# One transpose of 36 columns for the row maxima of both query tiles, and two copies of its rows

### Which function is being tuned?

```python
q_c = (c_q @ Wq_up).reshape(b, s, N_HEADS, HEAD_DIM)      # HEAD_DIM 8, N_HEADS 128
q_r = (x @ Wq_rope).reshape(b, s, N_HEADS, ROPE)          # ROPE 64
k_c = (c_kv @ Wk_up).reshape(b, s, N_HEADS, HEAD_DIM)
v_c = (c_kv @ Wv_up).reshape(b, s, N_HEADS, HEAD_DIM)
k_r = x @ Wk_rope
scores = (jnp.einsum('bqhd,bkhd->bhqk', q_c, k_c) + jnp.einsum('bqhd,bkd->bhqk', q_r, k_r)) / scale
attn = jax.nn.softmax(scores, axis=-1)
out = jnp.einsum('bhqk,bkhd->bqhd', attn, v_c)
```

### What does the change do?

The two buffers `nmax` become two halves of 64 columns of the tile that holds the rows of b1, which gets 128 partitions instead of 32. The maxima of query tile 0 lie in columns 0 to 3 of a half, those of tile 1 in columns 32 to 35. One transpose of columns 0 to 35 puts them into rows 0 to 3 and 32 to 35 of the bank. ScalarE copies them in two operations, one for each query tile. VectorE clears the shared tile once, ahead of the heads.

```diff
-        b1rows = sb(top, "b1rows", [NF, P])
+        rows_of_b1 = sb(top, "rows_of_b1", [P, P])
+        b1rows = rows_of_b1[0:NF, :]
...
-            nmax = [sb(ml, f"nmax{i}", [P, QT, GROUP]) for i in range(2)]
+            nmax = [rows_of_b1[:, 64 * i:64 * (i + 1)].rearrange("p (t h) -> p t h", t=QT) for i in range(2)]
...
                         if g:
-                            pe.wait_ge(m_row, g)
-                        for t in range(QT):
-                            last = pe.transpose(bank[2][0:GROUP, t * P:(t + 1) * P], nmax[g % 2][:, t, :], ident[:, :])
-                        last.then_inc(nt_ready, 1)
+                            pe.wait_ge(m_row, g * QT)
+                        both = rows_of_b1[:, 64 * (g % 2):64 * (g % 2) + 32 + GROUP]
+                        pe.transpose(bank[2][0:32 + GROUP, 0:P], both, ident[:, :]).then_inc(nt_ready, 1)
...
                         if h == 0:
-                            pe.wait_ge(m_row, g + 1)
+                            pe.wait_ge(m_row, (g + 1) * QT)
...
                         act.wait_ge(nt_ready, g + 1)
-                        act.activation(qmix[g % QBUF][96:100, :, :],
-                                       bank[2][0:GROUP, 0:T].unsqueeze(1).to_broadcast([GROUP, GROUP, T]), ACT.Copy,
-                                       bias=SHIFT / RSQRT).then_inc(m_row, 1)
+                        for t in range(QT):
+                            act.activation(qmix[g % QBUF][96:100, :, t * P:(t + 1) * P],
+                                           bank[2][32 * t:32 * t + GROUP, 0:P].unsqueeze(1).to_broadcast([GROUP, GROUP, P]),
+                                           ACT.Copy, bias=SHIFT / RSQRT).then_inc(m_row, 1)
...
+                    dve.memset(rows_of_b1[:, :], 0.0).then_inc(nm_cleared, 1)
+                    dve.wait_ge(nm_cleared, 1)
                     for g in range(FIRST, NG):
                         maxima(g + 1, 0)
```

More of the change, by code:

```diff
@@ L1190, in build @@
             mx_ready, nm_ready, nt_ready, m_row = sem("mx_ready"), sem("nm_ready"), sem("nt_ready"), sem("m_row")
+            nm_cleared = sem("nm_cleared")
             st_ready, ex_ready, p_hi, p_lo = sem("st_ready"), sem("ex_ready"), sem("p_hi"), sem("p_lo")
@@ L1498, in wo_slots @@
                             pe.wait_ge(nm_ready, NG * GROUP)
-                            pe.wait_ge(m_row, NG)
+                            pe.wait_ge(m_row, NG * QT)
                         for s in range(first, end):
```

### What did one profiled run look like?

One profiled execution on the slowest core, in us unless ns is written; L12 is line 12 of the kernel. 1 busy time (PEld: TensorE's weight loads), 2 busy tenths in 40 slices (PEclk: granted clock), 3 DMA queues, 4 the chain that ended last, 5 costly groups with the idle time before them and its releaser, 6 DMA issues.

```text
span 914.4 us, 19073 instructions
## 1 busy us (share of the span) xinstructions
PE 893.6 (98%) x6877; PEld 818.1 (89%) x6877; DVE 684.2 (75%) x1090; ACT 629.2 (69%) x1097; POOL 486.4 (53%) x330
## 2 busy tenths in 40 slices
PE   8999999999999999999999999999999999999997
PEld 7997888888887899999999999987789999899997
DVE  6456766668446578888888888996978888887754
ACT  5524343565445678888888888887678787887862
POOL 0220000135443897686777867773277667376663
PEclk9999999999999999999999999999999999999999
DMA  8565766778754798655556556556143342224221
GB/s 336 210 239 184 298 253 238 278 274 312 274 194 132 218 310 258 203 186 179 193 176 203 186 178 194 175 195 220 57 139 132 144 164 113 92 94 183 94 93 47
DMA packets 80792, 174.83 MB, mean 191 GB/s; under 512 B 7728, under 2 KB 57680, under 8 KB 78160
## 3 DMA queue, kind: packets, MB, share of 16 engines
q1 hardware_dynamic: 80016, 173.63, 54.8%
q10 hardware_dynamic: 704, 0.23, 0.1%
HBM read 161.51 MB, written 11.53 MB: 189 GB/s over the span
## 4 chain that ended last, share of the span: by engine, by line
PE 84%; DVE 7%; ACT 4%; DMA 3%; issue 2%; DVEq 0%; SPq 0%; ACTq 0%
PE bank L51 20%; PE bank L53 20%; PE bank L52 20%; PE bank L1456 4%; PE bank L1427 3%; PE bank L1457 3%; PE bank L1861 2%; PE bank L579 2%; PE bank L2148 2%; PE bank L1472 2%; DMA ring<-in_ctx_dram 1%; DMA ring<-in_L_xattn_Wq_dram 1%; PE bank L337 1%; DVE runmax L2439 1%; PE bank L1107 1%
## 5 line engine op out<-in xcount | busy, mean ns | idle before, releaser
L1038 POOL TENSOR_TENSOR wl<-ring,wh 128x1024 fp32r<-128x1024 f32 x68 | 161.9, 2405 | 0.0
L51 PE MATMUL bank<-act_all,W_all 128*128 128x256 f32 (+1 forms) x512 | 153.6, 300 | 1.4 <-POOL W_all L2389 1.0
L51 PE MATMUL bank<-act_all,wh 128*128 128x256 f32 x512 | 144.4, 282 | 0.8 <-DVE qq L1667 0.8
L52 PE MATMUL bank<-act_all,wh 128*128 128x256 f32 x512 | 144.1, 282 | 0.0
L53 PE MATMUL bank<-act_all,wl 128*128 128x256 f32 x512 | 143.8, 281 | 0.0
L53 PE MATMUL bank<-act_all,W_all 128*128 128x256 f32 (+1 forms) x512 | 143.6, 280 | 0.0
L543 POOL TENSOR_TENSOR xa_WT_l<-ring,xa_WT_h 128x1024 fp32r<-128x1024 f32 x16 | 43.4, 2733 | 174.4 <-ACT xa_WT_h L538 164.5
L2389 POOL TENSOR_TENSOR W_all<-rnd,W_all 128x512 fp32r<-128x512 f32 x72 | 92.1, 1290 | 56.4 <-ACT W_all L2274 51.1
L1674 DVE TENSOR_TENSOR pl<-bank,ph 128x512 f16<-128x512 f32 x128 | 88.1, 688 | 43.0 <-ACT ph L1603 40.2
L1035 POOL CAST wh<-ring 128x1024 fp32r<-128x1024 f32 x68 | 68.8, 1041 | 68.1 <-PE bank L53 67.5
L51 PEld LDWEIGHTS bank<-act_all,W_all 128*128 128x128 f32 x512 | 96.6, 189 | 2.6 <-POOL W_all L2389 1.6
(11 more groups left out here) (279 smaller groups left out, 2606.3 us busy)
## 6 DMA issues: line engine op xcount, KB each, us to landing
ring<-in_ctx_dram SPq DMA_DIRECT2D x16, 2048.0 KB, 7.9
ring<-in_L_attn_Wq_rope_dram SPq DMA_DIRECT2D x32, 1024.0 KB, 6.4
ring<-in_L_ffn_W_dram SPq DMA_DIRECT2D x14, 2048.0 KB, 7.7
panel<-in_L_ffn_W_dram SPq DMA_DIRECT2D x48, 512.0 KB, 4.4
w1p<-in_L_ffn_W_dram SPq DMA_DIRECT2D x16, 512.0 KB, 3.9
ring<-in_L_xattn_Wq_dram SPq DMA_DIRECT2D x2, 2048.0 KB, 11.8
ring<-in_L_xattn_Wk_dram SPq DMA_DIRECT2D x2, 2048.0 KB, 7.9
ring<-in_L_attn_Wo_dram SPq DMA_DIRECT2D x4, 1024.0 KB, 5.1
```

The source lines that it names most:

```text
L51: pe.matmul(out, lh, rh, start=start, stop=False, skip_group_check=True)
L52: pe.matmul(out, lh, rl, start=False, stop=False, skip_group_check=True)
L1038: pool.tensor_tensor(half_of(l, i), half_of(r, i), f32(half_of(h, i)), ALU.subtract).then_inc(w_lo, 1)
```

### How fast was the old version?

| | before |
|---|---|
| median of 3 runs | 915.51 us |
| lowest to highest | 913.9 to 917.75 us |
| profiled execution, its span | 914.4 us |
| TensorE matmul, busy | 893.6 us (98%) |
| VectorE, busy | 684.2 us (75%) |
| ScalarE, busy | 629.2 us (69%) |
| GpSimd, busy | 486.4 us (53%) |

### Did it help?

Run time stayed within half a per cent, up by 0.35%.

The changed kernel takes 918.89 us in the median of 9 runs (916.77 to 922.5), beside 915.64 us for the kernel before in as many runs (913.8 to 917.75). The ratio is 1.0035, with a 95% interval of 1.0022 to 1.0048: slower by about a third of a per cent.

The account below looks back on a forecast made before the run. The prediction took the heads to be bound by TensorE, with ScalarE's copies close behind. It added 2 us (2.4 from the heads, a few tenths for the memset, a little perhaps hidden) to 915.5: 917.5 us, range 913.0 to 921.0.

Parts of the forecast that it names:

- The way: Heads: TensorE's saved 0.11 us is swallowed waiting for ScalarE's longer copies of the maxima; each group's period grows about 0.08 us.
- The transpose: Heads, TensorE: two transposes hold it 0.22 us per group; one gives back 0.11 us, 3.5 us over 32 groups.
- The margin: Heads: ScalarE's copy of the maxima ends 0.13 us before TensorE's dependent weight load, about 0.10 free after 0.03 latency.
- The growth of the period: Each group of heads: 0.18 us more copying less 0.10 margin, about 0.08 us; 2.4 us over some 30 groups.
- The price of the two copies: Heads, ScalarE: two copies of 512 elements take 1.20 us where one of 1,024 took 1.02, 0.18 more.
- The strongest way to the other side: Heads: short copies overlap, the weight load hides the rest, TensorE keeps 32 x 0.11 us: 912 us; no separate chance given.
- its gap of 0.02: ScalarE: start gap of about 0.02 us assumed between the two short copies of 0.59 us each.
- the opposite case of 912 us: Heads: copies overlap and TensorE never waits, keeping 0.11 us in each of 32 groups; no separate chance given.
- The clearing of the tile: VectorE's memset of the shared tile comes once and costs a few tenths of a us.

### Why was the prediction right, and where it was not?

The prediction said 917.5 us, a loss of 2 us, within 913.0 to 921.0; measured were 918.89 us, 3.25 over the kernel before (ratio 1.0035, 1.0022 to 1.0048). The way was right, and so was the place of most of the loss: 2.5 us came in the rounds of the heads, where the prediction had 2.4. The rest was not in it: 2.4 us lost once and 1.3 us given back once. That these partly cancel, and that the total came within 1.4 us of the forecast, is in part luck.

**The main cause.** ScalarE's two copies read different rows of the bank, 0 to 3 and then 32 to 35, and so take 1.20 us in each group where one copy took 1.02; TensorE waits for them before the next group's transposed scores. ScalarE's stretch, from where TensorE releases it to the end of the copies, grows by 0.18 us, its lead had been only about 0.1, and the period of a group of heads grows from 9.53 to 9.61 us, though a transpose of 0.11 us is gone. With the second copy reading the same rows as the first, and nothing else altered, the pair takes 1.06 us, the period is 9.49 us and the kernel takes 914.95 us beside 916.05 for the kernel before.

**The transpose.** That the second transpose costs TensorE 0.11 us held: two took 0.22 us in the chain, the one of 36 columns takes 0.11.

**The margin.** The prediction put ScalarE's copy 0.13 us ahead of TensorE's weight load that needs it, 0.10 with a latency of 0.03. It held in kind; the latency showed as 0.05 us in the changed kernel (copies end at 510.14, load at 510.19), so the margin was 0.08. The growth of the period was put at 0.08 us and came out as 0.084 to 0.085. From ScalarE's stretch: 4.98 us in place of 4.80, less the margin of 0.08, is 0.10. From TensorE's distances: 0.11 saved, about 0.07 lost to the wait for the low parts of the rotary queries and about 0.13 at the two products around the wait for the maxima, is 0.09. Both waits lie inside ScalarE's stretch, so without the first the second should be longer by as much; that was not tried.

**The price of the two copies.** The prediction made it 1.20 us from two operations of 0.59 with a gap of 0.02. The number was measured to the hundredth, but the step from one copy made into two to 0.18 us more failed: with the copy of the kernel before split in two that read the same rows, the pair took 1.06 us, the period stayed at 9.53 us and the time did not move (1.0003, 0.9993 to 1.0012). The strongest way to the other side that the prediction named, overlapping copies, is thus what happens with a split whose parts stay on the same rows. The prediction had no term for the rows. It took its gap of 0.02 from a copy of 0.60 us and the copy of the maxima behind it (504.71 to 505.33), while in the same timeline an exponential starts 0.49 us after a copy of 0.60 us (503.59 to 504.08). That the price came out is luck in this step. The Trainium skill, "ScalarE: Activation LUTs", section "What ACT_TABLE_LOAD costs", says that ScalarE operations in a row overlap by about 93 ns. These traces agree with it for copies from the same rows (0.59 us long, the next starts after 0.50), and not for the copies of the changed kernel (the next starts after 0.61); here the measurement decides.

**What the prediction left out.** First, that TensorE had a second wait close by. With one transpose and a single copy from rows 0 to 3 the period falls to 9.47 us only, 0.06 under before and not 0.11, and with that copy halved it stays at 9.47: TensorE reaches the products of the next rotary queries before VectorE has read the bank that they overwrite. In the kernel before that reading ended 0.16 us ahead of TensorE's load, and 0.12 of it is the delay seen with one transpose, so 0.04 were free. This is read from the distances; no run moved VectorE's work. So the opposite case of 912 us, with the 0.11 us kept in every group, was out of reach even had the copies cost nothing. The kernel with one transpose and one full copy took 914.16 us (0.9982, 0.9973 to 0.9991), and part of that gain is the load told of next, not the transpose.

Second, two things outside the steady rounds. The shared tile alone, with the transposes and the copy of before, made the kernel faster (914.6 us beside 916.17; 0.9986, 0.9977 to 0.9995), as a load of weights behind the heads is waited for 4.94 us there, and 5.17 in the changed kernel, where the kernel before waits 6.49. And at the start of the heads TensorE waits once for the stored keys, 1.5 us in the changed kernel. This wait was 0.6 to 1.6 us in the four kernels with one transpose and at most 0.3 in the four with two, each seen in one profiled execution. In the changed kernel the transfer was issued 2.2 us later than before, at 317.36, ahead of the first transpose of the maxima at 322.04, so neither the transpose nor the copies delayed its issue; what did is open. In the profiled executions the sum is 0.3 us before the heads, 1.8 at their start, 2.5 over 30 groups, 0.3 in the last groups and 1.3 given back, 3.6 in all.

The clearing of the tile, for which the prediction put a few tenths, could not be seen: without it the shared tile took 915.0 us, with it 914.6, in runs that differ by 2.5 to 3 us within one kernel.

### What carries over to other kernels?

When an operation is split on an engine that others wait for, look which partitions each part reads: here the second copy of a pair cost 0.14 us more when it read from row 32 and not from row 0. A transpose that stacks two blocks on rows 32 apart saved TensorE 0.11 us and moved that price to ScalarE, which reads them. Before crediting an engine that runs without a gap with a saving, measure how far ahead of it each of its inputs is ready: here two of them were 0.13 and 0.16 us ahead, with 0.05 and 0.12 of that taken by the delay between engines, so 0.11 us could not be kept. And where rounds repeat, judge by the mean period over many rounds, which told 9.49 from 9.47 us here, and look apart at what happens once, as a load that lands 1.3 us sooner can hide half of the effect.

### What was not expected of the hardware?

Two ScalarE copies of 4 x 512 elements, each about 0.58 us, take 1.06 us from the same source rows and 1.20 from rows 0 to 3 and then 32 to 35, with the same output rows. Only these two cases of source rows were tried, and other distances were not. The trace of the kernel before has pairs that go the same way, though no run isolates them. Two copies of 64 x 256 read the same rows, 64 to 127, and write to rows 0 to 63 and then 64 to 127; the second starts 0.40 us after the first, which lasts 0.38. The exponential at 504.08 follows a copy of 0.60 us that starts at 503.59, both on all rows, and begins 0.11 us before its end:

```profile
502.17 0.38 ACT L1575 ACTIVATE qq<-bank 64x256 fp32r<-64x256 f32 x1
502.57 0.38 ACT L1576 ACTIVATE qq<-bank 64x256 fp32r<-64x256 f32 x1
...
504.08 0.59 ACT L1593 ACTIVATE bank<-bank 128x512 f32<-128x512 f32 x1
```

A load of the same 1,024 KB into the same place of the ring was waited for 6.5 us in two kernels and 4.9 to 5.2 us in six, each seen in one profiled execution. What all six share is a small tile enlarged and two tiny ones taken away; the cause is open.
